# Last small network of a cosine attention in four banks, and another maximum over partitions in a quantised network

## The chip, the cores and the metric

The kernel runs on all 8 cores of one Trainium2 chip. Each core computes 8 of the 64 batch rows of the result; no core talks to another. The metric is the device time in microseconds of the slowest core. The kernel before takes 2089.04 us, the median of 3 runs (2088.86 to 2089.74).

## The reference

`x` is 64 x 128 x 128 (batch, positions, width 128); a context of 64 x 77 x 128 is attended to. Eight stages follow each other, each `x = x + tanh(g) * f(layernorm(x))`: attention 0, mixture 0, cosine attention 1, quantised network 1, attention 2, mixture 2, attention 3, mixture 3. The two that the change touches, cut to what matters:

```python
# cosine attention 1, Q = layernorm(x)
x = Q + out @ wo + bo                    # out: attention with normed queries and keys
xn = _layernorm(x, ln2_g, ln2_b)
h = gelu(xn @ w1 + b1)                   # exact GELU, 128 -> 512
return x + h @ w2 + b2                   # 512 -> 128

# quantised network 1
def quantize_a16(x):
    amax = clip(max(abs(x)), 1e-08)      # over the WHOLE tensor, all 64 rows
    scale = 32767.0 / amax
    return clip(round(x * scale), -32768, 32767) / scale
x_sim = quantize_a16(x)
hidden = gelu(x_sim @ W_in_sim + b_in)   # weights quantised to 8 bit, by column
out = quantize_a16(hidden) @ W_out_sim + b_out
```

The two maxima over the whole tensor are why every core computes the first four stages (the quantised network up to its hidden layer) for all 64 batch rows, 16 groups of T = 4 rows. From its second layer on a core works only on its own 8 rows, the last 2 groups (`k.own()`).

## The kernel before, in words

The program is written engine by engine, in an order set by hand, with semaphores. A `Group` `g` is 4 batch rows, one 128 x 512 tile when turned; `g.u` is its parity and picks one of two buffers. `k.bank(b)` is one of 8 PSUM banks (128 x 512 fp32). `k.s_stage` is raised by VectorE (DVE) at a stage's end, and every engine waits for it at the next stage's begin. All products here are fp32, and the trace has two records for each of them.

**Cosine attention** (`CosineAttention`, stage `xattn1`, lines 1500 to 2115). The body of a group runs over its 4 rows b. The small network of group N (`mlp(g, step)`) is spread over the body of group N+1. All its products go through the one bank `MISC` (7): step 0 turns the normed rows, steps 1 to 4 are the four chunks of the first layer (L1679), of which each waits until ScalarE (ACT) has copied the last one out of the bank with the bias added (L1808, `hs`). Then one GELU over all four chunks, 128 x 2048 (L1812), and step 5, the second layer, 16 products (L1686, 32 records). DVE's `residual` then has three operations (L2023, L2027, L2029) behind its wait for the second layer (`y`): x2 with the gate and the bias, plus the bank, plus x; the last raises `fin`. The last group has no next body: after the loop its steps run one after another. Ahead of them stand, on DVE, the residual of group 14, that group's statistics (`ln_stats`), and `sums` (L1997 to L2008) and `norm_sums` (L2015) of group 15.

**Quantised network** (`QuantFfn`, stage `ffn1`, lines 2119 to 2340). DVE norms the last group and takes its largest absolute value; `scale` reduces the 16 columns of maxima to one for each partition (L2279), GpSimd (POOL) makes the maximum over partitions of it with `partition_all_reduce` (L2265), and DVE makes the scale out of that in three small operations (L2281, L2283, L2285). Then, over all 16 groups, DVE rounds the group to integers (L2291, L2294: `MAGIC` is added and taken away), PE makes the four chunks of the hidden layer (`up`, L2212) in banks 0 to 3, ACT the GELU of each (L2247), and DVE the largest of the group in one reduction over 128 x 2048 (L2300). After the last group `scale` runs again (POOL at L2267). DVE scales the output weights by the step of the hidden layer (L2332), rounds each of the two own groups in two operations over 128 x 2048 (L2305, L2307), and PE runs the second layer of each (`down`, L2221, 32 records a group). DVE's residual adds the bias (L2314) and then x (L2317). While this stage begins, the queue of SyncE (SP) loads 2048 KB of weights of the last mixture; nothing in these stages waits for it.

## Time and profile before

| what | us |
|---|---|
| median of 3 runs (lowest, highest) | 2089.04 (2088.86, 2089.74) |
| the profiled execution, slowest core (6) | span 2090.1 |
| the fastest core's span in it | 2067.6 |
| PE busy (share of the span) | 1890.7 (90%) |
| DVE busy | 1341.2 (64%) |
| ACT busy | 1111.9 (53%) |
| POOL busy | 637.3 (30%) |

The profiled execution is another one than the three that were timed. Its own time is that of its slowest core, given as the span from the first to the last instruction. Shares of busy time are averages over eight stages with different limits. The page also divides the span into 40 slices of 52 us and gives for each the busy tenths of PE and the TensorE clock that was granted, in tenths of full speed (9 is 90% or more):

```profile
PE   6999999969999997999999999999995959569599
...
PEclk9999999979999998999999999999996955575599
```

The change lies in slices 31 to 33 (1568 to 1724 us).

### The profile page before, as it was taken

How to read it: one execution, taken by the hardware profiler on the slowest of the kernel's cores; microseconds unless marked ns; L12 is line 12 of the kernel's file. 1: busy time of each engine (PE TensorE's matmuls, PEld its weight loads, DVE VectorE, ACT ScalarE, POOL GpSimd, SP SyncE). 2: the span in 40 equal slices, each digit the busy share in tenths (PEclk: the TensorE clock that was granted, in tenths of full speed). 3: DMA queues.
4: the chain of work that ended last, by engine and by line, in shares of the span. 5: the costliest groups of instructions: out<-in, count | busy, mean ns of one | idle time of the engine just before them, and what ended most of it. 6: DMA issues, size and time to landing. Idle time of an engine off the chain costs nothing.

```text
span 2090.1 us, 48042 instructions; the slowest of 8 cores (2067.6 to 2090.1 us)
## 1 busy us (share of the span) xinstructions
PE 1890.7 (90%) x19508; PEld 1457.1 (70%) x19508; DVE 1341.2 (64%) x3605; ACT 1111.9 (53%) x1659; POOL 637.3 (30%) x650
## 2 busy tenths in 40 slices
PE   6999999969999997999999999999995959569599
PEld 3666666658888885777777777777772346456498
DVE  3777777556666655766777777667753868548444
ACT  2555555523444433777777777777762814224221
POOL 3111221025555454223333433333320036243100
PEclk9999999979999998999999999999996955575599
DMA  7000000044543540000000000000001000200100
GB/s 200 12 9 9 9 9 9 3 98 92 115 90 85 115 87 9 5 7 5 5 4 5 4 5 5 8 4 2 2 1 41 0 19 1 101 13 1 41 1 11
DMA packets 33026, 64.86 MB, mean 31 GB/s; under 512 B 5465, under 2 KB 11464, under 8 KB 32040
## 3 DMA queue, kind: packets, MB, share of 16 engines
q1 hardware_dynamic: 31712, 61.43, 11.8%
q8 instruction: 156, 2.56, 0.5%
q10 hardware_dynamic: 1096, 0.37, 0.1%
q14 instruction: 62, 0.51, 0.1%
HBM read 60.70 MB, written 1.08 MB: 30 GB/s over the span
## 4 chain that ended last, share of the span: by engine, by line
PE 66%; DVE 6%; issue 3%; ACT 2%; POOL 2%; DMA 1%; SPq 0%; DVEq 0%; POOLq 0%; ACTq 0%
PE psum L1247 7%; PE psum L1653 5%; PE psum L1605 4%; PE psum L1607 4%; PE psum L1606 4%; PE psum L1225 3%; PE psum L1227 3%; PE psum L1226 3%; PE psum L1679 3%; PE psum L1619 3%; PE psum L1634 3%; PE psum L2212 3%; PE psum L2458 3%; PE psum L1686 3%; PE psum L1643 3%
## 5 line engine op out<-in xcount | busy, mean ns | idle before, releaser
L1896 POOL TENSOR_TENSOR sb_arena<-sb_arena 128x1024 f32<-128x1024 f32 x64 | 122.0, 1907 | 441.7 <-DVE sb_arena L1980 441.7
L1326 POOL TENSOR_TENSOR sb_arena<-sb_arena 128x512 f32<-128x512 f32 x144 | 185.8, 1299 | 214.0 <-DVE sb_arena L1438 134.1
L1438 DVE TENSOR_TENSOR sb_arena<-sb_arena,psum 128x512 f32<-128x512 f32 x160 | 108.6, 686 | 165.7 <-PE psum L1227 115.4
L1968 DVE TENSOR_REDUCE sb_arena<-sb_arena 77x16 f32<-77x1024 f32 (+1 forms) x128 | 154.3, 1205 | 71.1 <-ACT sb_arena L1759 50.2
L1301 ACT ACTIVATE sb_arena<-psum 128x512 f32<-128x512 f32 x160 | 95.7, 598 | 191.7 <-PE psum L1227 188.6
L1605 PE MATMUL psum<-sb_rounded 128*77 128x512 f32 (+1 forms) x384 | 182.3, 475 | 3.9 <-DVE sb_rounded L1961 3.9
L541 ACT ACTIVATE sb_arena<-psum 77x1024 f32<-77x1024 f32 x128 | 130.9, 1024 | 94.2 <-PE psum L428 94.2
L1247 PEld LDWEIGHTS psum<-sb_f_down,sb_arena 128*128 128x128 f32 x1280 | 166.5, 192 | 18.3 <-POOL sb_arena L1326 6.4
L1247 PE MATMUL psum<-sb_f_down,sb_arena 128*128 128x128 f32 x1280 | 169.7, 276 | 2.8 <-POOL sb_arena L1326 2.7
L1606 PE MATMUL psum<-sb_rounded 128*77 128x512 f32 (+1 forms) x384 | 151.9, 396 | 0.0
L1607 PE MATMUL psum<-sb_rounded 128*77 128x512 f32 (+1 forms) x384 | 151.9, 396 | 0.0
L236 POOL TENSOR_TENSOR sb_ln_ve<-sb_ln_mom,sb_eps 128x4 f32<-128x4 f32 x72 | 20.6, 287 | 408.5 <-DVE sb_ln_mom L230 408.5
L1225 PE MATMUL psum<-sb_rounded 128*128 128x512 f32 x320 | 140.9, 440 | 0.0
L1653 PEld LDWEIGHTS psum<-sb_arena 128*128 128x128 f32 x1024 | 121.4, 191 | 14.2 <-issue 10.4
L1227 PE MATMUL psum<-sb_rounded 128*128 128x512 f32 x320 | 128.1, 400 | 0.0
L1653 PE MATMUL psum<-sb_arena 128*128 128x128 f32 x1024 | 126.7, 277 | 1.2 <-ACT sb_arena L1781 1.2
L1226 PE MATMUL psum<-sb_rounded 128*128 128x512 f32 x320 | 127.2, 397 | 0.0
L626 DVE TENSOR_REDUCE sb_arena<-psum 128x8 f32<-128x616 f32 x128 | 101.4, 792 | 35.4 <-PE psum L408 35.4
L408 PE MATMUL psum<-sb_arena 32*128 32x308 f32 x512 | 104.2, 482 | 5.6 <-DVE sb_arena L626 5.6
L244 DVE TENSOR_SCALAR sb_arena<-sb_x,sb_ln_mom,sb_ln_rstd 128x128 f32<-128x128 f32 x228 | 87.5, 473 | 19.8 <-POOL sb_ln_rstd L238 19.8
L1988 DVE TENSOR_TENSOR sb_arena<-psum,sb_arena 77x1024 f32<-77x1024 f32 x64 | 78.1, 1221 | 24.4 <-PE psum L1607 19.8
L1605 PEld LDWEIGHTS psum<-sb_rounded 128*77 128x77 f32 (+1 forms) x384 | 61.5, 160 | 40.9 <-issue 19.4
(294 smaller groups left out, 4478.6 us busy)
## 6 DMA issues: line engine op xcount, KB each, us to landing
sb_arena<-f_spread SPq DMA_DIRECT2D x32, 1024.0 KB
sb_arena<-f_spread SPq DMA_DIRECT2D x2, 2048.0 KB
sb_arena<-in_ctx_T_dram SPq DMA_DIRECT2D x20, 154.0 KB, 2.2
sb_arena<-in_ctx_tok_dram SPq DMA_DIRECT2D x16, 154.0 KB
sb_x<-in_x_dram SPq DMA_DIRECT2D x2, 1216.0 KB, 14.8
sb_x_wide<-in_f_w_dram SPq DMA_DIRECT2D x1, 2048.0 KB, 9.1
sb_arena<-in_f_w_dram SPq DMA_DIRECT2D x4, 512.0 KB, 7.6
sb_x<-in_x_dram SPq DMA_DIRECT2D x1, 1152.0 KB, 9.2
```

Of the source, the lines that this page charges most:

```text
L541: act.activation(a.pT[m % 2][:, 2 * hf:2 * hf + 2, :], k.psum[0:S, a.ST[2 * hf]:a.ST[2 * hf] + 2, :], ACT.Exp).then_inc(s["exp"], 1)
L1225: pe.matmul(out, high, f.xh[g.u], start=True, stop=False)
L1226: pe.matmul(out, high, f.xl[g.u], start=False, stop=False)
L1227: return pe.matmul(out, low, f.xh[g.u], start=False, stop=True)
L1247: last = pe.matmul(k.bank(f.Y)[:, t * P:(t + 1) * P], f.h[c % f.ring][:, t * P:(t + 1) * P], w.down[:, c, :], start=(c == 0 and t == 0), s ...
L1326: pool.tensor_tensor(f.h[c % f.ring], f.prod[c % 2], f.spread[g.u][:, c, :], ALU.mult).then_inc(s["h"], 1)
L1605: pe.matmul(bank, high[:, own], w_high[:, cols], start=True, stop=False)
L1606: pe.matmul(bank, high[:, own], w_low[:, cols], start=False, stop=False)
L1607: last = pe.matmul(bank, low[:, own], w_high[:, cols], start=False, stop=True)
L1653: last = pe.matmul(k.bank(f.O)[:, b * P:(b + 1) * P], f.qts[:, p, :], f.ms[:, p, :], start=(p == 0), stop=(p == f.pairs - 1))
L1896: pool.tensor_tensor(q, q, f.inv[1].unsqueeze(2).broadcast_to([P, HEADS, f.hd]), ALU.mult).then_inc(s["qn"], 1)
L1968: dve.tensor_reduce(f.ss[j][0:n], f.sq[j][0:n].rearrange("p (h d) -> p h d", h=HEADS), AX, ALU.add).then_inc(s["ss" + e], 1)
```

## The change

In the cosine attention, the last group's network goes chunk by chunk: its four first-layer products go into banks 0 to 3, ACT makes the GELU of each straight out of its bank with the bias added, and the second layer's products of a chunk wait for that chunk. In every group's residual the first two operations run before the wait for `y`, and one that reads the bank is left behind it.

In the quantised network the maximum over partitions no longer uses POOL: DVE copies the 128 x 1 maxima to 128 x 128 (`f.rows`), PE turns them into a bank (`everywhere`), and DVE takes the maximum of each row, so each partition has the maximum over all. The last group's largest value is taken in four reductions, one a chunk. The hidden layer is rounded chunk by chunk, two operations over 128 x 512 each, and the second layer waits for each chunk. The output weights are not scaled any more: the step is a scalar of the residual, which is one operation, and POOL adds the bias to x at the stage's begin.

```diff
@@ -1728,11 +1728,23 @@
...
             project(k.first(f.stage), 0, what)
+        def mlp_last(g):
+            N = g.n
+            mlp(g, 0)
+            pe.wait_ge(s["xT2s"], N + 1)
+            for c in range(f.mc):
+                pe.matmul(k.bank(c), f.w1[:, c, :], f.xT2, start=True, stop=True).then_inc(s["h"], 1)
+            for c in range(f.mc):
+                pe.wait_ge(s["hs"], N * f.mc + c + 1)
+                for t in range(T):
+                    last = pe.matmul(misc[:, t * P:(t + 1) * P], f.h[:, c, t * P:(t + 1) * P], f.w2[:, c, :],
+                                     start=(c == 0 and t == 0), stop=(c == f.mc - 1), skip_group_check=True)
+            last.then_inc(s["y"], 1)
+
         k.over_groups(f.stage, body)
...
         turn_finished(k.last(f.stage).back(2))
-        for step in range(f.mc + 2):
-            mlp(k.last(f.stage), step)
+        mlp_last(k.last(f.stage))
...
@@ -1859,9 +1871,11 @@
...
         copy_finished(k.last(f.stage).back(2))
-        for step in range(f.mc + 1):
-            mlp(k.last(f.stage), step)
-        gelu(k.last(f.stage))
+        last = k.last(f.stage)
+        mlp(last, 0)
+        for c in range(f.mc):
+            act.wait_ge(s["h"], last.n * f.mc + c + 1)
+            act.activation(f.h[:, c, :], k.bank(c), ACT.Gelu, bias=f.b1[:, c:c + 1]).then_inc(s["hs"], 1)
...
@@ -2019,14 +2033,15 @@
...
             N = g.n
-            dve.wait_ge(s["y"], N + 1)
             dve.scalar_tensor_tensor(out=f.x2a, in0=f.x2, scalar=k.tanh_g[:, 1:2],
...
             dve.wait_ge(s["gated"], 2 * N + 1)
-            dve.tensor_tensor(f.x2, f.x2a, k.bank(f.MISC).rearrange("p (t d) -> p t d", t=T), ALU.add).then_inc(s["gated"], 1)
+            dve.tensor_tensor(f.x2, f.x2a, g.tiles(k.x), ALU.add).then_inc(s["gated"], 1)
             dve.wait_ge(s["gated"], 2 * N + 2)
-            dve.tensor_tensor(g.tiles(k.x), g.tiles(k.x), f.x2, ALU.add).then_inc(s["fin"], 1)
+            dve.wait_ge(s["y"], N + 1)
+            dve.tensor_tensor(g.tiles(k.x), f.x2, k.bank(f.MISC).rearrange("p (t d) -> p t d", t=T),
+                              ALU.add).then_inc(s["fin"], 1)
             if last:
...
@@ -2129,9 +2144,10 @@
...
         f.hid_scale = k.cut(f.fc)
-        f.amax_h = k.cut(k.NG)
+        f.amax_h = k.cut(k.NG - 1 + f.fc)
         f.max_x, f.max_h, f.all_x, f.all_h = k.cut(1), k.cut(1), k.cut(1), k.cut(1)
-        f.inv, f.scale_x, f.scale_h = k.cut(1), k.cut(1), k.cut(1)
+        f.inv, f.scale_x, f.scale_h, f.step_h = k.cut(1), k.cut(1), k.cut(1), k.cut(1)
+        f.rows = k.two(P)
         assert k.at <= f.above
...
@@ -2200,6 +2216,9 @@
...
+    def chunk(f, g, c):
+        return f.hid[g.u][:, c * TILE:(c + 1) * TILE]
+
     def pe(f, pe):
...
@@ -2212,10 +2231,15 @@
...
+        def everywhere(i, sem, done):
+            pe.wait_ge(sem, 2)
+            pe.transpose(k.bank(f.Y[i])[:, 0:P], f.rows[i], k.ident[:]).then_inc(done, 1)
+
         def down(g):
-            pe.wait_ge(s["hq"], g.n + 1)
-            wait(pe, s["added"], g.n - 1)
+            if g.u == 1:
+                pe.wait_ge(s["scale_h"], 1)
             for c in range(f.fc):
+                pe.wait_ge(s["hq"], g.n * f.fc + c + 1)
                 for t in range(T):
...
@@ -2230,9 +2254,10 @@
...
             k.ln_transpose(pe, g, k.order_f1(g.n), f.xn, f.TURN[g.u])
+        everywhere(0, s["max_x"], s["all_x"])
         pe.wait_ge(s["win"], 1)
         k.over_groups(f.stage, lambda g, has_prev, has_next: up(g))
-        pe.wait_ge(k.s_prep, k.prepared(f.stage))
+        everywhere(1, s["max_h"], s["all_h"])
         for g in k.own():
...
@@ -2254,17 +2279,18 @@
...
         k.weights_in(act, f.stage)
-        act.wait_ge(s["scale_x"], 4)
+        act.wait_ge(s["scale_x"], 5)
         k.over_groups(f.stage, lambda g, has_prev, has_next: gelu(g))
...
         k.ln_rstd(pool, k.last(f.stage), k.order_f1(k.NG - 1))
-        pool.wait_ge(s["max_x"], 1)
-        pool.partition_all_reduce(f.all_x, f.max_x, P, bass.bass_isa.ReduceOp.max).then_inc(s["all_x"], 1)
-        pool.wait_ge(s["max_h"], 1)
-        pool.partition_all_reduce(f.all_h, f.max_h, P, bass.bass_isa.ReduceOp.max).then_inc(s["all_h"], 1)
+        pool.wait_ge(k.s_xn, k.order_f1(k.NG - 1) + 1)
+        pool.wait_ge(s["link"], f.PREP)
+        for g in k.own():
+            pool.tensor_tensor(g.tiles(k.x), g.tiles(k.x), f.bout[:].unsqueeze(1).broadcast_to([P, T, P]),
+                               ALU.add).then_inc(s["yt"], 1)
...
@@ -2274,14 +2300,18 @@
...
-        def scale(amax, largest, taken, everywhere, all_in, out, done):
+        def scale(i, amax, largest, taken, everywhere, all_in, out, done):
             dve.tensor_reduce(largest, amax, AX, ALU.max).then_inc(taken, 1)
+            dve.wait_ge(taken, 1)
+            dve.tensor_copy(f.rows[i], largest.broadcast_to([P, P])).then_inc(taken, 1)
             dve.wait_ge(all_in, 1)
+            dve.tensor_reduce(everywhere, k.bank(f.Y[i])[:, 0:P], AX, ALU.max).then_inc(done, 1)
+            dve.wait_ge(done, 1)
             dve.tensor_scalar(everywhere, everywhere, 1e-8, None, ALU.max).then_inc(done, 1)
-            dve.wait_ge(done, 1)
+            dve.wait_ge(done, 2)
             dve.reciprocal(f.inv, everywhere).then_inc(done, 1)
-            dve.wait_ge(done, 2)
+            dve.wait_ge(done, 3)
             dve.tensor_scalar(out, f.inv, 32767.0, None, ALU.mult).then_inc(done, 1)
...
@@ -2296,43 +2326,48 @@
...
                 integers(g.next().next())
-            dve.wait_ge(s["gelu"], (g.n + 1) * f.fc)
-            dve.tensor_reduce(f.columns(f.amax_h, g, 1), f.hid[g.u], AX, ALU.max,
-                              apply_absolute_value=True).then_inc(s["hmax"], 1)
+            if has_next:
+                dve.wait_ge(s["gelu"], (g.n + 1) * f.fc)
+                dve.tensor_reduce(f.columns(f.amax_h, g, 1), f.hid[g.u], AX, ALU.max,
+                                  apply_absolute_value=True).then_inc(s["hmax"], 1)
+                return
+            for c in range(f.fc):
+                dve.wait_ge(s["gelu"], g.n * f.fc + c + 1)
+                dve.tensor_reduce(f.amax_h[:, g.n + c:g.n + c + 1], f.chunk(g, c), AX, ALU.max,
+                                  apply_absolute_value=True).then_inc(s["hmax"], 1)
         def quantise_hidden(g):
-            N = g.n
-            dve.tensor_scalar(f.hid[g.u], f.hid[g.u], f.scale_h, MAGIC, ALU.mult, ALU.add).then_inc(s["round"], 1)
-            dve.wait_ge(s["round"], N + 1)
-            dve.tensor_scalar(f.hid[g.u], f.hid[g.u], MAGIC, None, ALU.subtract).then_inc(s["hq"], 1)
+            for c in range(f.fc):
+                h, n = f.chunk(g, c), g.n * f.fc + c
+                dve.tensor_scalar(h, h, f.scale_h, MAGIC, ALU.mult, ALU.add).then_inc(s["round"], 1)
+                dve.wait_ge(s["round"], n + 1)
+                dve.tensor_scalar(h, h, MAGIC, None, ALU.subtract).then_inc(s["hq"], 1)
         def residual(g):
-            N = g.n
-            dve.wait_ge(s["down"], N + 1)
-            wait(dve, s["added"], N - 1)
-            y = f.t[g.u].rearrange("p (t d) -> p t d", t=T)
-            dve.tensor_tensor(y, k.bank(f.Y[g.u]).rearrange("p (t d) -> p t d", t=T),
-                              f.bout[:].unsqueeze(1).broadcast_to([P, T, P]), ALU.add).then_inc(s["yt"], 1)
-            dve.wait_ge(s["yt"], N + 1)
-            dve.tensor_tensor(g.tiles(k.x), g.tiles(k.x), y, ALU.add).then_inc(s["added"], 1)
+            dve.wait_ge(s["down"], g.n + 1)
+            dve.wait_ge(s["yt"], g.n + 1)
+            dve.scalar_tensor_tensor(out=g.tiles(k.x), in0=k.bank(f.Y[g.u]).rearrange("p (t d) -> p t d", t=T),
+                                     scalar=f.step_h, in1=g.tiles(k.x), op0=ALU.mult, op1=ALU.add).then_inc(s["added"], 1)
...
         dve.wait_ge(s["amax"], k.NG)
-        scale(f.amax_x, f.max_x, s["max_x"], f.all_x, s["all_x"], f.scale_x, s["scale_x"])
+        scale(0, f.amax_x, f.max_x, s["max_x"], f.all_x, s["all_x"], f.scale_x, s["scale_x"])
         dve.tensor_scalar(f.hid_scale, f.win_step, f.all_x, 1.0 / 32767.0, ALU.mult, ALU.mult).then_inc(s["scale_x"], 1)
-        dve.wait_ge(s["scale_x"], 4)
+        dve.wait_ge(s["scale_x"], 5)
         integers(k.first(f.stage))
...
         k.over_groups(f.stage, largest_hidden)
-        dve.wait_ge(s["hmax"], k.NG)
-        scale(f.amax_h, f.max_h, s["max_h"], f.all_h, s["all_h"], f.scale_h, s["scale_h"])
-        dve.tensor_scalar(f.wout[:], f.wout[:], f.all_h, 1.0 / 32767.0, ALU.mult, ALU.mult).then_inc(k.s_prep, k.PREP)
-        dve.wait_ge(s["scale_h"], 3)
+        dve.wait_ge(s["hmax"], k.NG - 1 + f.fc)
+        scale(1, f.amax_h, f.max_h, s["max_h"], f.all_h, s["all_h"], f.scale_h, s["scale_h"])
+        dve.wait_ge(s["scale_h"], 4)
         for g in k.own():
             quantise_hidden(g)
+            if g.n == 0:
+                dve.tensor_scalar(f.step_h, f.all_h, 1.0 / 32767.0, None, ALU.mult).then_inc(k.s_prep, k.PREP)
+        dve.wait_ge(k.s_prep, k.prepared(f.stage))
         for g in k.own():
...
         dve.wait_ge(s["added"], k.OWN)

```

## Rows read from the trace of the kernel before

**Rows 1.** All cores: span in us, mean granted TensorE clock.

```profile
core 2: 2084.5 us, clock 0.928
```

**Rows 2.** Windows, core 6: busy us of PE, PEld, DVE, ACT, POOL (instructions); clock; DMA share; GB/s.

```profile
1150.00:1560.00 410.00, 406.57 (x4242) 316.10 (x4241) 287.08 (x808) 312.16 (x412) 133.71 (x136) 1.00 0.01 4
1574.32:1593.34 19.02, 13.95 (x40) 7.47 (x40) 0.30 (x1) 4.66 (x5) 0.00 (x0) 0.55 0.00 0
1609.84:1667.80 57.96, 57.92 (x128) 25.27 (x128) 46.47 (x45) 49.02 (x63) 0.00 (x0) 0.95 0.00 1
1675.10:1685.00 9.90, 9.82 (x64) 9.66 (x64) 3.70 (x5) 0.00 (x0) 0.00 (x0) 0.74 0.00 0
1685.70:2090.10 404.40, 312.73 (x2000) 244.74 (x2000) 235.30 (x555) 118.27 (x187) 117.12 (x104) 0.70 0.07 24
```

**Rows 3.** Chain of waits, core 6, last group's small network: start us, us, what.

```profile
1574.32 2.09 PE psum L1679 x2
1576.43 0.70 ACT sb_arena L1808
...
1585.71 1.92 ACT sb_arena L1812
...
1587.67 5.66 PE psum L1686 x32
```

**Rows 4.** Timeline, core 6, weight loads of L2212: start, us, engine, line, operation.

```profile
1611.68 0.33 PEld L2212 LDWEIGHTS psum<-sb_x,sb_arena 128*128 128x128 f32 x1 [0.52 <-issue]
...
1612.53 0.33 PEld L2212 LDWEIGHTS psum<-sb_x,sb_arena 128*128 128x128 f32 x1 [0.52 <-issue]
```

**Rows 5.** Windows, core 6, in which one kind of product runs.

```profile
1620.00:1640.00 20.00, 20.00 (x48) 8.90 (x47) 18.08 (x18) 18.15 (x24) 0.00 (x0) 1.00 0.00 0
1676.00:1680.00 4.00, 4.00 (x21) 4.00 (x21) 1.40 (x2) 0.00 (x0) 0.00 (x0) 0.50 0.00 0
1681.00:1684.00 3.00, 3.00 (x29) 3.00 (x28) 1.39 (x2) 0.00 (x0) 0.00 (x0) 1.00 0.00 0
```

**Rows 6.** Timeline, core 6, residual of group 14 and first sum of group 15.

```profile
1563.62 0.75 DVE L2023 SCALAR_TENSOR_TENSOR sb_arena<-sb_arena,sb_tanh_g,sb_x_b 128x512 f32<-128x512 f32 x1 [5.09 <-PE psum L1686]
...
1567.06 0.66 DVE L1997 TENSOR_TENSOR sb_arena<-psum,sb_x_bo 128x512 f32<-128x512 f32 x1
```

**Rows 7.** Chain of waits, core 6, quantised network.

```profile
1600.68 6.94 issue
...
1668.61 2.30 DVE sb_arena L2300
...
1671.21 0.36 POOL sb_arena L2267
...
1672.13 0.40 DVE sb_f_wout L2332
...
1673.75 1.24 DVE sb_arena L2307
...
1675.13 9.84 PE psum L2221 x64
...
1684.99 0.70 DVE sb_arena L2314
```

**Rows 8.** Instructions by line, core 6: count, duration ns min/median/max, first and last start us, form.

```profile
L320 DVE TENSOR_SCALAR sb_a_bo<-sb_a_bo,sb_tanh_g x3: 274/275/280, 34.0 to 1862.8; 128x128 f32<-128x128 f32 x3
...
L252 PE MATMUL psum<-sb_ident,sb_arena x168: 272/273/477, 10.1 to 1994.8; 128*128 128x128 f32 x168
...
L626 DVE TENSOR_REDUCE sb_arena<-psum x128: 782/790/800, 25.4 to 412.6; 128x8 f32<-128x616 f32 x128
...
L578 POOL TENSOR_TENSOR sb_x<-sb_x,sb_a_bo x16: 1260/1280/1285, 34.4 to 384.7; 128x512 f32<-128x512 f32 x16
...
L1426 DVE TENSOR_TENSOR sb_rounded<-sb_arena,sb_rounded x18: 691/1652/1672, 443.8 to 1823.1; 128x512 fp32r<-128x512 f32 x18
```

**Rows 9.** Instructions by line, core 2.

```profile
L2317 DVE TENSOR_TENSOR sb_x<-sb_x,sb_arena x2: 692/692/693, 1684.9 to 1688.4; 128x512 f32<-128x512 f32 x2
```

## The prediction

> **What bounds the kernel now.** The cores' spans come first: the time is that of the slowest core, here core 6 with 2090.1 us, and core 2, which ended 5.6 us earlier [rows 1], shows that a part of the order among cores is made late. The windows come next. In the middle of the cosine attention PE is busy for 406.6 of 410 us at the full clock, so nothing that only DVE, ACT or POOL saves there reaches the end. At the stage's end and in the quantised network PE is not full, and the granted clock falls to 0.55, 0.95 and 0.74 in three windows; behind them lie 404.4 us at 0.70 that the diff doesn't touch [rows 2]. Then the chain of waits, from 1563 to 1686 us: one engine after another, little side by side. Any step shortened there moves everything behind it, as each later stage waits for the stage semaphore. The span is 1.1 us above the median of the runs, 2089.04; I work out a gain on the span and take it from the median.
>
> **The last group's small network.** Before, a chunk is a matmul pair of 2.09 us, then ACT's copy of 0.70 out of the one bank, then the next pair: 2.85 a chunk, 11.4 for four; GELU over 128x2048 is 1.92, the second layer 5.66 [rows 3]. From 1574.32 to 1593.33 that is 19.0 us. After, four first-layer products go to four banks without a wait, ACT's GELU reads each bank beside them, and the second layer follows at once: its chunk 0 has been ready since the second product. What stays is PE work. At the low level (1.2 GHz) a 128x512 record takes 0.85 us (weight loads 1611.68 and 1612.53) [rows 4]; at 2.4 GHz 48 took 20 us, 0.43 with the edges cut; the 128x128 records take 4.0/21 = 0.19 low and 3.0/29 = 0.10 high [rows 5]. All low: 8 x 0.85 + 32 x 0.19 = 12.9. But PE now works without a pause. From the mean clocks [rows 2], 0.55 over 19.02 us is 1.9 us high at the end, so the clock rose 3.8 us into the second layer; 0.95 over 57.96 us is 5.8 us low; 0.74 over 9.90 is 5.1 low. So a stretch of steady work starts low for 3.8 to 5.8 us; I take 4.9. That is 5.8 records of 128x512, then 2.2 x 0.43 = 0.9, then 32 x 0.10 + 0.3 for the last one = 3.5: 9.3 us (8.8 to 9.7; 12.9 if the rise stays away). Gain 9.7, ends 6.1 and 10.2.
>
> **The residual behind it.** It had three operations after the second layer; now two run ahead of the wait, on an idle DVE, and one of 0.69 stays. For group 15 that is 0.75 + 0.02 + 0.69 + 0.02 = 1.5 less. Group 14's residual is on the chain as well: DVE had idled 5.09 us when its y came at 1563.6, and group 15's first sum, L1997, started at 1567.06, behind that residual and the statistics [rows 6]. It comes 1.44 earlier; PE's last attention product, its other input, ends at 1565.4, just ahead of the new start of 1565.6. For the other groups the product's wait is passed later in DVE's order, and what queues behind it (the next group's square sums) waits no longer: `fin` falls at the same time. PE's 406.6 of 410 us hide it; without this cover it would be at most 1.4 a group. I cost it at 0.
>
> **The first maximum over partitions.** The chain stands for 6.94 us from DVE's L2279 until POOL's reduction starts, 7.33 to the end of that; the second one, at 1671.21, took 0.36 and 0.1 to get there [rows 7]. So nearly all of the first is something paid once (POOL's queue; POOL did nothing in that time that the rows show), and the changed kernel has no such instruction at all. In its place: a copy to 128x128, the nearest row a 128x128 tensor_scalar of 0.275; a PE transpose, 0.27 high and 0.48 low [rows 8]; a DVE reduction out of PSUM. 128x616 is 0.79 [rows 8] and 128x2048 is 2.30 [rows 7]: 1.05 ns an element, 0.28 for 128 and 0.68 for 512. With 0.04 at each hand-over: 0.28 + 0.48 + 0.28 + 0.14 = 1.2. No row is this copy: it is 0.15 at the least (half the elements' time, as if it went twice as fast) and 0.5 at the most. I take 1.2 and add 0.4 for POOL, which now adds the bias to its two groups of x in just this place, 2 x 1.28 us [rows 8]. Gain 7.3 - 1.6 = 5.7; ends 4.5 and 6.3. The same chain replaces the second reduction, 0.5, with no POOL beside it: it costs 0.7 (0.4 to 0.9). The DMA of the later expert weights lies under the old pause; nobody here waits for it.
>
> What that POOL work costs DVE can be bounded. A DVE tensor_tensor of 128x512 takes 0.69 alone and 1.65 in the stage where POOL multiplies beside it [rows 8], so one operation can lose 0.96. The Trainium skill (SBUF — State Buffer, section "SBUF: two separate sides") has DVE and GpSimd share a port pair under an exclusive lock, where "the loser fully blocks", for DVE operations in a two-port mode or with two SBUF inputs. The row agrees. By that rule the 128x128 copy, issued 0.9 us after POOL's first addition, waits until 0.4 us later, or, if POOL keeps the pair, until both are through: a rival below.
>
> **The last maximum and the rounding.** DVE's 128x2048 reduction of 2.30 us stands behind the last GELU (1668.59). By chunks only the last need stand there, but the previous group's 2.30 us reduction ends at 1667.5, so four of 0.68 run behind each other from there: 1670.2, against 1670.9. Gain 0.8 (0.5 to 0.95). Then the output weights are no longer scaled (0.40), and rounding goes by chunk: PE started at 1675.13, 3.0 us after 1672.13 [rows 7]; now after two operations of about 0.45 and the hand-over of 0.14, 1.1. Gain 1.9. The 64 records of the second layer took 9.84 us [rows 7]. DVE rounds a chunk in 0.9, PE needs 8 x 0.19 = 1.5 for one in the low level and 0.8 in the high one; by then DVE is three chunks ahead. No change (-1 to +1, by where the clock rises). The `step_h` operation of 0.15 stands in that lead. At the end two operations of 0.70 [rows 7] become one of 0.75 that reads PSUM: gain 0.7; POOL's sum has long been ready. The 58 us of the first layer stay PE's; low for about 5 us as now: 0, and -2.8 if no cool-down comes before it.
>
> **Sum.** 1.4 + 9.7 + 1.5 + 5.7 - 0.7 + 0.8 + 1.9 + 0.7 = 21.0. Two tenths more on other cores' longer small networks don't matter. 2089.0 - 21.0 = 2068.
>
> **What lies behind.** The stage ends on core 6 at 1686.4, with 404 us left. Core 2 ends it at 1688.4 + 0.7 = 1689.1 [rows 9] and its span at 2084.5 [rows 1]: 395 left, for the same program. Moving the stages by 21 us can land any core in either course. If core 2 had 404, the time would be 2.7 above my forecast; if all had 395, core 2 would set it, at 6 below.
>
> **The rivals.**
> (A) The small network stays low to its end: 12.9 instead of 9.3, 2071.6. For it: in the window of rows 2 the four products ran low from first to last. Against it: they had ACT's pauses between them, and in steady work the rise came after 3.8 to 5.8 us. 0.12.
> (B) The courses behind change: all cores near 395, 2062 (0.15), or the late core at 404 or more, 2071 to 2076 (0.12). The two cores above speak for either.
> (C) The lock takes DVE's copy and more: POOL's 2.56 us start at 1599.8, end at 1602.4, the copy would start 1.7 late instead of 0.4: 2069.3. For it the 1.65 of rows 8; against it that the copy has one SBUF input. 0.08. [...]
> (D) Slower: the clock doesn't rise in the first layer of the quantised network. In that place 128 records at 0.85 are 109 us instead of 58: +51, less 21 from the rest, 2119. Each us spent low costs half a one, so it decides from 42 us more in the low state. Against it: 0.95 there now, and the same steady work. 0.03.
> (E) The change doesn't do what it says: four banks filled, but PE still in step with ACT (GELU out of PSUM of about 0.8 against 0.85 a pair at the high clock), and the courses behind give the rest back: 2083 to 2089, 0.04. Faster steps against a bound PE elsewhere speak for nothing of the kind in these rows.
>
> **How the numbers follow.** The forecast has 0.46, for 2065 to 2071 by its own terms. With A, B and C the range is 2060 to 2075. About 0.2 % is 4 us and is what can be told from no change. Faster by more has 0.46 + 0.12 + 0.27 + 0.08, and a little of E: 0.94; within 0.03; slower 0.03.
>
> **What would show it.** Second-layer start less than 8 us after the first product of the last small network, no wait of PE for ACT between, and a clock that rises within it. L1997 about 1.4 us after the last y. From the 128x16 reduction of x's maxima to the first rounding about 2 us, where 8.2 was, with no POOL reduction; DVE's copy to 128x128 near 0.3, longer if the lock holds it. PE's second layer about 1.1 us after the scale. Core 6's stage end near 1665.4. It would be wrong if the 7 us before the first reduction were a thing that another POOL instruction now pays, if copy, transpose and reduction took over 3 us, or if the part after 1686 lasted beyond 410 us on a late core.

## The result, and the profile after

Ratio of the runs of the changed kernel to those of the kernel before: 0.9894, 95% interval 0.9873 to 0.9915. Of 2089.04 us that is 2066.9, 22.1 us less (17.8 to 26.5). A second measurement gave 0.9897 (0.9873 to 0.9921). Forecast: 2068.
The time is that of the slowest core, and which core that is changes from run to run. The spans of all cores in the profiled execution (span, mean clock), the slowest and the fastest:

```profile
core 0: 2066.8 us, clock 0.922
...
core 6: 2045.1 us, clock 0.937
```

A sharper measure is needed to weigh single steps. For every core I take from the trace the **stretch** from the start of group 14's second layer in the cosine attention to the start of the quantised network's last DVE operation; what follows that operation's start is the **part behind**. What the change is meant to save is in the stretch; the part behind runs the same code before and after. (Every group's residual in the cosine attention changed too, ahead of the stretch.)

| kernel | stretch on the 8 cores, us | mean | part behind, us |
|---|---|---|---|
| before | 123.9 to 126.0 | 124.9 | 392.5 to 404.4 |
| changed | 102.5 to 103.5 | 103.0 | 390.9 to 403.5 |

The stretch is 21.9 us shorter, 21.3 to 23.0 by core, and the same 22 us are in the time. The part behind took 390.9 to 393.7 us on five cores of the changed kernel and 400.1 to 403.5 on three; before, 392.5 to 396.1 on five and 403.1 to 404.4 on three.

The chain of waits on core 0, the slowest (start us, us, what), through the residual of group 14, the small network, and the first maximum over partitions. It answers to [rows 3], [rows 6] and the first of [rows 7]:

```profile
1563.76 0.70 DVE sb_x L2043
...
1565.77 0.59 DVE sb_arena L2011
...
1572.95 5.23 PE psum L1736 x8
1578.18 3.59 PE psum L1740 x32
...
1581.86 0.70 DVE sb_x L2043
...
1587.48 0.18 DVE sb_arena L2305
...
1587.68 0.49 DVE sb_arena L2307
...
1588.21 0.49 PE psum L2236
...
1588.73 0.30 DVE sb_arena L2309
...
1589.06 0.17 DVE sb_arena L2311
```

The small network is two pieces of PE work with nothing between: 8.82 us, where [rows 3] had 19.0 with ACT after every chunk. Behind y stands one DVE operation, twice. The maximum takes four steps instead of 6.94 us of "issue": 1.58 us from the 128x16 reduction (L2305) to L2311, where it was 7.53 on core 6 of the kernel before:

```profile
1600.50 0.18 DVE sb_arena L2279
...
1608.03 0.17 DVE sb_arena L2281
```

The same chain of the changed kernel at the end of the quantised network, for the rest of [rows 7]:

```profile
1646.27 2.29 DVE sb_arena L2331
...
1648.56 2.38 DVE sb_arena L2336 x4
...
1652.87 0.50 DVE sb_arena L2342
...
1653.87 9.37 PE psum L2245 x64
...
1663.27 0.76 DVE sb_x L2349
```

The four small reductions of the last group (L2336) stand in a row behind the previous group's large one, as worked out; PE starts 1.0 us behind the scale; one operation is left at the end. The windows of core 0 (us, busy us of PE, PEld, DVE, ACT, POOL, clock, DMA share, GB/s) answer to [rows 2]:

```profile
1572.95:1581.77 8.82, 8.80 (x40) 5.81 (x40) 1.65 (x3) 2.75 (x4) 0.00 (x0) 0.82 0.00 0
1590.86:1648.60 57.74, 57.74 (x128) 25.30 (x128) 46.52 (x46) 48.74 (x63) 0.00 (x0) 0.95 0.00 1
...
1664.10:2066.80 402.70, 312.14 (x2000) 244.65 (x2000) 234.81 (x554) 117.83 (x187) 117.02 (x104) 0.71 0.07 24
```

In the small network the clock is 0.82 instead of 0.55: it rose 3.2 us into it (0.82 is 64% of 8.82 us high). On the other seven cores it rose 5.1 to 5.9 us into it, on all eight before the second layer, whose 32 records then took 3.7 us; before, they took 5.4 to 6.6. The long first layer is what it was, 57.7 us at 0.95.

### The profile page after: what moved, and what is told of

It reads as the page before. It is cut to its first block, busy times and chain, and to the rows that moved or that the text cites. A ratio compares the mean times of both kernels' runs of the same rounds, so it can differ in the third digit from the quotient of the medians.

```text
span 2066.8 us, 48076 instructions; the slowest of 8 cores (2045.1 to 2066.8 us)
## 1 busy us (share of the span) xinstructions
PE 1883.6 (91%) x19510; PEld 1455.0 (70%) x19510; DVE 1344.3 (65%) x3622; ACT 1108.5 (54%) x1658; POOL 635.1 (31%) x650
## 4 chain that ended last, share of the span: by engine, by line
PE 67%; DVE 5%; issue 2%; ACT 2%; POOL 2%; DMA 1%; SPq 0%; DVEq 0%; POOLq 0%; ACTq 0%
PE psum L1247 7%; PE psum L1653 5%; PE psum L1605 4%; PE psum L1606 4%; PE psum L1607 4%; PE psum L1225 4%; PE psum L1227 3%; PE psum L1226 3%; PE psum L1619 3%; PE psum L1634 3%; PE psum L1679 3%; PE psum L2493 3%; PE psum L2231 3%; PE psum L1643 3%; PE psum L1686 2%
## 5 line engine op out<-in xcount | busy, mean ns | idle before, releaser
L244 DVE TENSOR_SCALAR sb_arena<-sb_x,sb_ln_mom,sb_ln_rstd 128x128 f32<-128x128 f32 x228 | 88.8, 480 | 18.7 <-POOL sb_ln_rstd L238 18.7
```

## The experiments

### One part of the change at a time

`net_only` has the cosine attention's part of the change and the old quantised network, `quant_only` the reverse.

> Only the cosine attention's part of the change: four banks, GELU by chunk, one residual operation behind the wait; the quantised network as before. Measured on each core is the stretch from the start of group 14's second layer to the start of the last DVE operation of the quantised network: 123.9 to 126.0 us before, 102.4 to 103.5 in the changed kernel. Theory (the parts add up, each by its own steps): 1.4 + 9.7 + 1.5 = 12.6 us less here, a stretch of about 112.4, time about 2076.8, small network from its first product to the end of its second layer 8.8 to 9.7 us. Rival (the clock ties the parts): with the pause of the first maximum still there, PE starts the 128 products of the quantised network lower for longer, or the gain is the same but the rest of the changed kernel's 22 us was made by the clock: then this part alone gives under 10 or over 15 us.

> Only the quantised network's part of the change; the cosine attention as before. Theory (sum of parts): 5.7 - 0.7 + 0.8 + 1.9 + 0.7 = 8.4 us less by the prediction, 9.4 by what the changed kernel's stretch leaves (22.0 less 12.6); stretch about 116, time about 2080. Rival (the parts are tied by the clock): under 7 or over 12 us. The step from the maxima of x to the scale is 2.0 us shorter or more than the 7.3 of before in any case; by the theory it takes 1.6 us.

| kernel | ratio (interval) | stretch, us | mean | less than before |
|---|---|---|---|---|
| net_only | 0.9942 (0.9916 to 0.9968) | 110.8 to 113.2 | 111.8 | 13.1 |
| quant_only | 0.9944 (0.9927 to 0.9961) | 115.1 to 115.9 | 115.5 | 9.5 |
| both | 0.9894 (0.9873 to 0.9915) | 102.5 to 103.5 | 103.0 | 21.9 |

13.1 + 9.5 = 22.6 against 21.9: the parts add up within 0.7 us, and the rival that the clock ties them falls. In `net_only` the small network took 8.7 to 10.2 us from its first product to the end of its second layer, in the changed kernel 8.8 to 10.2, before 18.7 to 19.9. In `quant_only` and in the changed kernel the way from the 128x16 reduction to the first rounding is 2.28 us on every core; before it was 6.1 to 9.6, mean 7.5. So the removed reduction cost not one price but one that spread over 3.4 us between cores. Both times come out 12 us under the kernel before; their intervals of 3.6 to 5.4 us to either side don't tell the 13.1 from the 9.5, the stretches do.

### What the 7 us before POOL's first reduction were

`early_reduce`, `late_load`, `one_gelu` and `whole_rounding` have one time each (2086.9, 2086.9, 2064.5 and 2072.1 us), too few to weigh; of them I read the stretch and its steps on eight cores. `early_reduce` puts one more such reduction where POOL idles:

```diff
         rstd2(k.last(f.stage))
+        pool.partition_all_reduce(k.pool_paused[:], k.eps[:, 0:1], P, bass.bass_isa.ReduceOp.max)
```

> The kernel before, with one more POOL reduction over partitions of a constant, at the end of the cosine attention's POOL program, where POOL idles for 26 us. Theory (the 6.94 us before the first reduction are paid once by POOL, by whoever uses such an instruction first): they move to the extra one, the first real one takes 0.5 us like the second, and the stretch is 6.9 us shorter, about 118. Rival 1 (paid at each first use behind other POOL work): the real one still waits about 7 us. Rival 2 (the 2048 KB load that runs in the same microseconds makes it long): the extra reduction, with no load beside it, starts within 3 us of the instruction ahead of it, where it was 9.0, and the real one is short too.

`late_load` starts the 2048 KB load one stage later:

```diff
-        wait(sp, k.s_stage, k.ORDER.index("xattn1") + 1)
+        wait(sp, k.s_stage, k.ORDER.index("ffn1") + 1)
```

> The kernel before, with the 2048 KB load of the last mixture's weights started one stage later, so that it no longer runs beside the first POOL reduction. Theory (paid by POOL, whatever else moves): still 6 to 7 us of waiting before the reduction. Rival (the load delays it): the wait falls to 0.5 to 3 us and the stretch by 4 to 6.5.

POOL's timeline in `early_reduce`, core 4 (start, us, engine, line, operation, idle before it); L1916 is the extra reduction, L2266 the first real one:

```profile
1564.07 1.01 POOL L1890 TENSOR_TENSOR sb_arena<-sb_arena,sb_minus_half 128x4 f32<-128x4 f32 x1
1570.66 0.38 POOL L1916 PARTITION_ALL_REDUCE sb_pool_paused<-sb_eps  x1 [5.59 <-issue]
...
1591.70 1.06 POOL L238 TENSOR_TENSOR sb_ln_rstd<-sb_ln_ve,sb_minus_half 128x4 f32<-128x4 f32 x1
1602.22 0.38 POOL L2266 PARTITION_ALL_REDUCE sb_arena<-sb_arena  x1 [9.45 <-issue]
```

Both stand behind an ordinary POOL operation, and both wait: 5.59 us and 9.45 us (by core 5.6 to 5.7 and 7.5 to 10.2). So it is not paid once; it is paid each time POOL goes from ordinary operations to this reduction, and the second one of the kernel before was cheap because nothing ordinary ran between. In `late_load`, core 7, with no load beside it:

```profile
1603.12 0.38 POOL L2265 PARTITION_ALL_REDUCE sb_arena<-sb_arena  x1 [5.69 <-issue]
```

5.69 us. The other 3.3 us of core 6 before (9.03) and 3.8 of core 4 above go with the load, so both theories were half right: 5.6 to 5.9 us on the eight cores of `late_load` are the switch, the rest is there only with the 2048 KB load beside it. The load also makes the spread between cores. With it, before, on cores 1 and 7:

```profile
1597.04 0.38 POOL L2265 PARTITION_ALL_REDUCE sb_arena<-sb_arena  x1 [6.91 <-issue]
```

```profile
1607.19 0.38 POOL L2265 PARTITION_ALL_REDUCE sb_arena<-sb_arena  x1 [10.34 <-issue]
```

From the 128x16 reduction to the first rounding it is 6.1 to 9.6 us with the load and 4.8 to 5.1 without. The moment of the load doesn't explain the size: on both of these cores it began 2.0 us ahead of the end of POOL's last ordinary operation and took about 7 us. What does stays open. So of the 5.3 us that the first maximum gives in the mean (7.5 to 2.3), moving the load alone would have given 2.6 (7.5 to 4.9). The mean stretch of `late_load` is 122.8, 2.2 less than before. The mean stretch of `early_reduce` was 126.1, none of it won.

### What makes the small network short

`one_gelu` keeps the four banks and puts one GELU over 128x2048 behind four bias additions; the second layer waits for it:

```diff
+            pe.wait_ge(s["gelu"], N + 1)
             for c in range(f.mc):
-                pe.wait_ge(s["hs"], N * f.mc + c + 1)
...
-            act.activation(f.h[:, c, :], k.bank(c), ACT.Gelu, bias=f.b1[:, c:c + 1]).then_inc(s["hs"], 1)
+            act.activation(f.h[:, c, :], k.bank(c), ACT.Identity, bias=f.b1[:, c:c + 1]).then_inc(s["hs"], 1)
+        gelu(last)
```

> The changed kernel, but in the last small network ACT only adds the bias of each of the four banks, and one GELU over 128x2048 follows, for which the second layer waits. Theory (the gain is PE's, out of four banks and of steady work that brings the clock up): the eight first-layer records as in the changed kernel (5.2 to 6.6 us by core, a rise of the clock within them), then a wait of PE of 0.7 + 1.9 = 2.7 us and the second layer at the high level, 3.6: about 12 from first product to end instead of 8.8 to 10.2. Rival (the wait lets the clock fall again or stops its rise): the second layer takes over 4.5 us. Either way the four banks make the larger part, as 19.0 was before.

The chain on cores 0 and 4, and windows of core 4's pause, core 4's second layer and core 0's second layer:

```profile
1567.88 5.35 PE psum L1736 x8
1573.26 0.70 ACT sb_arena L1878
1573.98 1.92 ACT sb_arena L1824
1575.94 3.85 PE psum L1740 x32
```

```profile
1565.58 6.00 PE psum L1736 x8
...
1574.28 6.78 PE psum L1740 x32
```

```profile
1571.56:1574.28 2.72, 0.00 (x1) 0.00 (x0) 0.00 (x0) 2.60 (x2) 0.00 (x0) 0.88 0.00 0
1574.28:1581.05 6.77, 6.77 (x32) 6.58 (x32) 0.00 (x0) 0.00 (x0) 0.00 (x0) 0.54 0.00 0
...
1575.94:1579.78 3.84, 3.84 (x32) 3.65 (x32) 0.00 (x0) 0.00 (x0) 0.00 (x0) 1.00 0.00 0
```

Core 0 does what the theory says, 11.9 us, with the second layer at the high level. Core 4 shows the rival: the clock had risen in the first layer, fell again in the pause, and was low for 6.2 of the second layer's 6.77 us (0.54); 15.5 us in all. Of the eight, six had 11.7 to 12.4 us, two (4 and 7) 15.5 and 14.6. So of the 9.5 us that the small network gives, 7.3 are the four banks (19.4 before to 12.1, the mean of the six) and 2.3 the GELU by chunk; and on two of eight cores the pause costs as much again or more. The mean of the eight is 12.9, against 9.9 without the pause.

The 9.5 can be split another way. Before, PE waited for ACT three times 0.76 us between the chunks and 2.72 ahead of the second layer, 5.0 in all; in the changed kernel it waits for nothing. The other 4.5 us are PE's own work, the same 40 records: the first layer's eight took 8.4 us in four pairs and now 6.3 in a row, the second layer's 32 took 6.1 in the mean and now 3.7. In the second layer that is the clock alone, as `one_gelu` has the 32 in 3.84 us at 1.00 behind the same pause; how much of the first layer's part is the clock's and how much comes of running without gaps isn't separated.

### Rounding by chunk

`whole_rounding` rounds a group in two operations over 128x2048 again, and PE waits for all of it:

```diff
+            pe.wait_ge(s["hq"], g.n + 1)
             for c in range(f.fc):
-                pe.wait_ge(s["hq"], g.n * f.fc + c + 1)
...
-            for c in range(f.fc):
-                h, n = f.chunk(g, c), g.n * f.fc + c
...
+            h = f.hid[g.u]
...
```

> The changed kernel, but the hidden layer of each own group is rounded in two operations over 128x2048 again, and the second layer of a group waits for all of it. Theory: PE's second layer starts 2.6 us behind the scale instead of 1.0, the stretch is 1.5 to 1.9 us longer on each core (about 104.8). Rival (PE's products are then closer together and the clock rises earlier, so part comes back): the second layer takes 8.4 us or less from first product to last instead of 8.9 to 9.4, and the stretch is under 1 us longer.

From its chain of waits, core 3:

```profile
1659.78 1.30 DVE sb_arena L2341
...
1661.10 1.24 DVE sb_arena L2343
...
1662.38 9.83 PE psum L2245 x64
```

PE starts 2.6 us behind the scale, 1.6 us later than with chunks. The second layer then took 9.7 to 10.3 us on the eight cores, mean 9.9, against 8.9 to 9.0 on seven of the changed kernel and 9.4 on core 0. The mean stretch was 105.8, 2.8 us longer. So the rival, that part would come back, is wrong in its sign: waiting longer costs 1.6 us of start and about 0.9 more of second layer. The products, their operands and their count are the same in both; the clock is not. The second layer on core 3 of `whole_rounding`, then of the changed kernel:

```profile
1662.38:1672.21 9.83, 9.82 (x64) 9.63 (x64) 3.18 (x4) 0.00 (x0) 0.00 (x0) 0.74 0.00 0
```

```profile
1649.20:1658.11 8.91, 8.90 (x64) 8.71 (x64) 6.43 (x16) 0.00 (x0) 0.00 (x0) 0.82 0.00 0
```

That is 5.1 us at the lower level against 3.2. Over the eight cores it is 5.3 against 3.3 in the mean, 2.0 us more, and as each of them costs half, that is the 0.9.

### POOL in DVE's way

The last three kernels test the lock that the prediction priced at 0.4 us and at 1.7 as a rival. `pool_out_of_the_way`:

```diff
 # QuantFfn.pool, ahead of the two bias additions
+        pool.wait_ge(s["hmax"], 1)
 # Attention.pool, ahead of the two memsets of 77x2048
+        pool.wait_ge(k.s_xn, L0 + 1)
```

> The changed kernel with two waits of POOL more. Its bias additions wait until the 58 us of products run, and at the begin of the attentions 2 and 3 its two memsets of 77x2048 wait until DVE has normed the first group. Theory (a POOL operation holds DVE's two-port operations off): DVE's copy of the maxima takes 0.24 instead of 0.47 (0.2 us less in the stretch), and DVE's four norm operations at the begin of each attention take 1.1 us instead of 4.1, so that each of the two stages is about 3 us shorter: the part behind the quantised network 6 us shorter, 384 to 398 by core, time about 2061. Rival (the operations behind the memset are held off instead, or the clock's course decides): the four take 1.1, but the part behind is within 2 us of before on most cores, 390 to 404.

`second_on_pool` adds, after the bias additions, the reduction of the hidden layer's maxima, and takes the copy and the transpose of that one out:

```diff
+        pool.wait_ge(s["max_h"], 1)
+        pool.partition_all_reduce(f.all_h, f.max_h, P, bass.bass_isa.ReduceOp.max).then_inc(s["all_h"], 1)
...
-        everywhere(1, s["max_h"], s["all_h"])
```

> As pool_out_of_the_way, and the second maximum over partitions, that of the hidden layer, is POOL's reduction again; the first stays a copy, a transpose and a reduction. Theory (POOL pays 5.6 us when it goes from ordinary instructions to such a reduction, before the semaphore wait, and 3.4 more where a large load runs beside): it pays them under the 58 us of products, the reduction starts 0.1 us behind DVE's last maximum and takes 0.4, and the stretch is 0.6 us shorter than in pool_out_of_the_way, about 102.2. Rival (the cost falls behind the wait): about 5 us longer.

`memset_behind_weights` adds to `second_on_pool` one more wait of the memsets; it ran beside the changed kernel:

```diff
         pool.wait_ge(k.s_xn, L0 + 1)
+        pool.wait_ge(k.s_prep, k.prepared(w.stage))
```

> As second_on_pool, and at the begin of attentions 2 and 3 POOL's memsets also wait until DVE has scaled that attention's weights. In pool_out_of_the_way the last of these three small operations (L320) took 1.91 us beside the memset, 0.28 otherwise, and PE's first transpose started behind it. Theory (the lock): from the start of the four norm operations to PE's first transpose 1.9 us, where it was 3.5 and in the changed kernel 4.9; the part behind the quantised network 387 to 395 us on most cores, time about 2056. Rival (the memset is then late for the values, which wait for it, and what was won is paid there): the first transpose comes earlier, but the part behind stays at 390 to 397.

> The changed kernel once more, beside the next one on the same chip. If the 22 us of the first measurement are the stretch's 22 us: ratio 0.989 to 0.990, stretches of 102.4 to 103.5 us by core, the part behind 390 to 404 us.

DVE's timeline of the copy, first in the changed kernel (core 0), with POOL's 2.49 us of additions beside it, then in `pool_out_of_the_way` without:

```profile
1586.81 2.49 POOL L2292 TENSOR_TENSOR sb_x<-sb_x,sb_f_bout 128x512 f32<-128x512 f32 x2 [1.23 <-DVE sb_arena L244]
...
1587.68 0.47 DVE L2307 COPY sb_arena<-sb_arena 128x128 f32<-128x128 f32 x1
```

```profile
1591.88 0.23 DVE L2309 COPY sb_arena<-sb_arena 128x128 f32<-128x128 f32 x1
```

0.47 against 0.23: the copy was held 0.24 us. It was issued at 1587.68 and POOL's first addition, half of 2.49 us from 1586.81, ended at 1588.06; the copy ended at 1588.15, so it fits a copy that waits for POOL's first addition and then goes ahead of the second. On all eight cores the copy ended 0.08 us behind the first addition. POOL's spans are rough, so the moment is not shown to a tenth; that it did not wait for both additions is. The same thing, only longer, stands at the begin of attentions 2 and 3, where POOL's memsets run. In the changed kernel, core 0, they hold DVE's four norm operations:

```profile
1666.85 3.54 POOL L978 MEMSET sb_arena<- 77x2048 f32 x2
1666.93 4.11 DVE L244 TENSOR_SCALAR sb_arena<-sb_x,sb_ln_mom,sb_ln_rstd 128x128 f32<-128x128 f32 x4 [1.48 <-POOL sb_ln_rstd L238]
```

In `pool_out_of_the_way` (core 3) the four norm operations are free, and the last small one is caught instead; in `memset_behind_weights` (core 0) none is:

```profile
1669.35 1.11 DVE L244 TENSOR_SCALAR sb_arena<-sb_x,sb_ln_mom,sb_ln_rstd 128x128 f32<-128x128 f32 x4 [1.48 <-POOL sb_ln_rstd L238]
...
1670.52 3.76 POOL L979 MEMSET sb_arena<- 77x2048 f32 x2 [1.21 <-DVE sb_arena L244]
1670.63 1.91 DVE L320 TENSOR_SCALAR sb_a_bo<-sb_a_bo,sb_tanh_g 128x128 f32<-128x128 f32 x1
```

```profile
1661.95 1.12 DVE L244 TENSOR_SCALAR sb_arena<-sb_x,sb_ln_mom,sb_ln_rstd 128x128 f32<-128x128 f32 x4 [1.54 <-POOL sb_ln_rstd L238]
...
1663.24 0.28 DVE L320 TENSOR_SCALAR sb_a_bo<-sb_a_bo,sb_tanh_g 128x128 f32<-128x128 f32 x1
...
1663.84 1.09 PE L252 MATMUL psum<-sb_ident,sb_arena 128*128 128x128 f32 x4 [5.65 <-DVE sb_arena L244]
```

From the start of the norm operations to PE's first transpose it was 4.9 us in the changed kernel, 3.5 in the first of these and 1.9 in the last, on every core and in both attentions. In the first of them the expectation (1.1 us for the four, so 3 us an attention) held for the four operations, but half of it was lost again at L320; in the last the gain is the 3 us.

| kernel | ratio (interval) | stretch mean | part behind, us | mean |
|---|---|---|---|---|
| changed_again | 0.9897 (0.9873 to 0.9921) | 103.0 | 391.0 to 404.0 | 399.9 |
| pool_out_of_the_way | 0.9833 (0.9787 to 0.9880) | 102.5 | 389.9 to 396.8 | 391.9 |
| second_on_pool | 0.9847 (0.9790 to 0.9905) | 101.6 | 389.9 to 396.8 | 391.8 |
| memset_behind_weights | 0.9860 (0.9841 to 0.9878) | 102.3 | 384.3 to 395.0 | 389.9 |

All three beat the kernel before. Against the changed kernel it is closer: each interval overlaps with both of its own, the last by 0.0005, though all ten times of the three (2055.1 to 2062.9 us) lie below all six of the changed kernel (2063.2 to 2072.8). The last has the narrowest interval, 1.4% below the kernel before and 0.37% below the changed one that ran with it. Their order among themselves can't be told. The mean of the part behind moves by itself: in the changed kernel it was 395.2 us the first time and 399.9 the second, by how many cores took the long course. So the means above don't size the gain of the waits; the two courses do it better. In `memset_behind_weights` four cores had 384.3 to 387.0 us and four 394.4 to 395.0, where the changed kernel had 391 to 394 and 400 to 404: each 6 us or more shorter, where twice the 3 us of one attention makes 6. The rival, that the values would wait for the late memset and the part behind stay at 390 to 397, falls by the four cores under 390. That POOL's reduction costs nothing where the switch falls under other work is shown in `second_on_pool` on core 7:

```profile
1600.98 2.78 POOL L2293 TENSOR_TENSOR sb_x<-sb_x,sb_f_bout 128x512 f32<-128x512 f32 x2 [13.81 <-DVE sb_arena L2338]
1651.60 0.38 POOL L2296 PARTITION_ALL_REDUCE sb_arena<-sb_arena  x1 [47.84 <-DVE sb_arena L2308]
```

It starts 0.14 us after DVE's maximum, on every core, though ordinary additions ran before it: the 5.6 us lay in the 47.8. From the small reduction of the hidden layer's maxima to its first rounding it is 1.30 us, 0.46 less than in `pool_out_of_the_way`; 0.6 was expected. The stretch is 0.9 shorter in the mean, the rest of which is not this step's. By the steps the best build would thus keep the transpose for the first maximum, whose switch nothing hides, and POOL for the second.

## Why the prediction held, point by point

The time came out right, and most of its steps did; one step had its cause wrong, and several sizes were off both ways. The steps in the mean of the eight cores, us:

| step, from and to | before | after | gain | forecast |
|---|---|---|---|---|
| end of group 14's second layer to the small network's first product | 10.7 | 9.3 | 1.5 | 1.4 |
| the small network | 19.4 | 9.9 | 9.5 | 9.7 |
| its end to the first 128x16 reduction | 7.2 | 5.7 | 1.4 | 1.5 |
| that to the first rounding (first maximum) | 7.5 | 2.3 | 5.3 | 5.7 |
| the long first layer | 57.4 | 57.0 | 0.4 | 0 |
| start of the last GELU to the small reduction of the hidden layer's maxima | 3.1 | 2.1 | 1.1 | 0.8 |
| that to the second layer's first product | 4.2 | 2.8 | 1.4 | 1.2 (1.9 - 0.7) |
| the second layer | 9.6 | 9.0 | 0.6 | 0 |
| its end to the last operation | 0.8 | 0.0 | 0.7 | 0.7 |
| sum | | | 21.9 | 21.0 |

- **Group 14's residual, 1.44 expected.** y to the first sum of group 15: 1563.6 to 1567.06 before, 1563.7 to 1565.7 after, 1.4 less. The first product comes 9.28 us after the end of y's products, where it was 10.73. For the groups before it nothing was forecast, and from one group's second layer to the next it is 46.36 us before and 46.33 after. Held.
- **The small network, 9.7 (6.1 to 10.2).** 9.3 (8.8 to 9.7) was forecast for it; core 0 had 8.82, but the other seven 9.8 to 10.2, mean of all 9.9: the clock rose 5.1 to 5.9 us into it there, where 4.9 had been taken. Before, the eight had 18.7 to 19.9, mean 19.4; I had read one of the shorter, core 6, with 19.0. The two errors nearly cancel, which is luck: gain 9.5. The rival A (it stays low to its end) showed on no core of this kernel; `one_gelu` shows that it takes a pause of PE to bring something like it.
- **The residual behind it, 1.5.** One operation of 0.70, as worked out; 1.4 less.
- **The first maximum, 5.7 (4.5 to 6.3).** On core 6's old 7.53 us the gain is 5.95, but by core it is 3.8 to 7.3, 5.3 in the mean. POOL's hold on the copy was 0.24, taken as 0.4, and it did not last through both additions, so the rival C, the hold through both, falls. What failed is the reading behind the number: the prediction said that the 7 us are "something paid once". `early_reduce` shows that they are paid at each change from ordinary operations to this one (5.6 us), and `late_load` that 3.3 of core 6's 9.0 us belong to the load for which I had said that "nobody here waits". The changed kernel has neither cost, so the term stood although its account was wrong. That the term stood is luck, because the diff takes POOL's reduction out whole. Where the same reading had been used to move the reduction early, it would have been wrong by all 7 us.
- **The last maximum, 0.8 (0.5 to 0.95).** From the start of the last GELU to the end of the maxima 3.1 us before, 2.0 to 2.1 after: 1.05, a little over the end of the range. The forecast's own end points, 1670.9 and 1670.2, give 0.7 and not 0.8; the step it had too long is the four reductions, which follow each other every 0.6 us (2.38 for four) and not every 0.68. The second maximum over partitions cost 1.0 to 1.2 instead of 0.5, about as taken.
- **The second layer, no change (-1 to +1).** The size was off, inside its bounds: 9.3 to 9.9 us on the eight cores before, 8.9 to 9.0 on seven cores after and 9.4 on core 0. `whole_rounding` brings the longer ones back, 9.7 to 10.3. With the last maximum, the first layer and the rounding this makes 1.5 us more than forecast, and the first maximum and the small network 0.6 less; the table shows the 0.9 between 21.0 and 21.9.
- **The long first layer, 0.** 56.8 to 58.2 us before, 56.8 to 58.0 after; the clock rose in it on every core, so the rival D falls. The rival E does too: PE didn't wait for ACT in the small network.
- **What lies behind.** In the kernels that leave those stages alone the cores have a short course, 391 to 398 us, or a long one, 400 to 405. Which cores and how many changes from run to run, and `whole_rounding` had none in the long one (392.5 to 398.5). In the first profile of the changed kernel core 0 had both a late start and the long course and set the time, 2066.8; cores in the short course ended at 2045 to 2052. That the changed kernel came out about 1 us from the forecast rests on one core still taking the long course, which the prediction had to assume and could not derive. Neither form of the rival B (all cores near 395, or another core later at 404) set the time. What differs is the clock. From the last load of attention 3's context (L731) to its last output (L1064), core 0 and then core 1:

```profile
1834.10:1932.10 98.00, 78.01 (x496) 52.35 (x496) 68.23 (x120) 35.26 (x57) 33.62 (x31) 0.54 0.03 7
```

```profile
1825.10:1914.90 89.80, 63.07 (x496) 42.57 (x496) 68.15 (x121) 33.87 (x57) 33.58 (x31) 0.69 0.03 8
```

The same 496 records kept PE busy for 78.0 and 63.1 us, at 0.54 and 0.69; over the whole part behind the clock was 0.71 and 0.75. What puts a core's clock on one course or the other stays open.

## What to carry to other kernels

Where a chain passes from PE to ACT and back through one bank, give each chunk a bank: of 9.5 us here 5.0 were the waiting, and much of the rest is that PE without pauses got its high clock before the second layer on every core. Before POOL does such a reduction on the path, look at what it did before it and what is loaded beside it: the switch cost 5.6 us here, up to 4.6 more with a load, and it can be put under other work, since 47.8 us of other engines' work hid it in `second_on_pool`. And look for POOL operations, memsets too, beside DVE operations on the path; keeping POOL's memsets out of the way took 3.0 us out of the begin of each attention, more than most of the counted steps.

## What the runs showed of the hardware

- A change of POOL from ordinary operations to `partition_all_reduce` takes 5.6 to 5.9 us; with a 2048 KB load beside it 6.9 to 10.3 by core. A second reduction with no ordinary operation between starts 0.1 us behind its input and takes 0.35. The way back to ordinary operations always fell where POOL idled for 13 us or more, so no run shows whether it costs anything.
- POOL's memset of 77x2048 (3.54 us for two) holds DVE's tensor_scalar of 128x128 off: four take 4.1 us instead of 1.1, one 1.91 instead of 0.28. The Trainium skill (SBUF — State Buffer, section "SBUF: two separate sides") says that the one that comes second "fully blocks"; the trace agrees for POOL's additions too, where DVE's copy took 0.47 instead of 0.23.
- The same second layer of 32 records in `one_gelu` took 3.85 us on six cores and 5.4 and 6.8 on two, after the same pause of 2.7 us: the clock makes one program's cores differ by 3 us in a step of 4.
